# A new attention order, the tail of a turn laid among the next turn's projections, five turns per pass of TensorE's loop, and a unit's transposed result in bank 7

### What does this kernel compute?

```python
x = _layernorm(x + _L0_attn_ref(x, ...))   # linear attention with decay: 8 heads of 64, phi = elu + 1, sigmoid gate
x = _layernorm(x + _L0_ffn_ref(x, ...))    # token shift, sigmoid(r) * (relu(k)**2 @ W_v)
x = _layernorm(x + _L1_attn_ref(x, ...))   # softmax attention: 16 query heads of 16, 4 key and value heads
x = _layernorm(x + _L1_ffn_ref(x, ...))    # 256 -> 1024 -> 256, with a sine of the hidden value

# _L1_attn_ref
scores = jnp.einsum('bghnd,bhsd->bghns', q, k)
attn = jax.nn.softmax(scores / SCALE, axis=-1)
out = jnp.einsum('bghns,bhsd->bghnd', attn, v)
return out @ Wo + bo
```

### What was edited?

The table `ATTENTION` is written anew. The steps from the last unit's last values on (`TAIL`) are taken out of the end of the turn and laid among the next turn's transposes and first projections by `across_turns`; each engine now runs a list of (turn, step) pairs. TensorE's loop has 3 passes of 5 turns each in place of 15 passes of one; ACT, POOL and DVE keep 15 passes, and each of them closes after the loop with the tail of the last turn. The transpose `tr` of a unit's result goes to bank 7 in place of a bank of the maxima. The copy `O_T` moves from the buffer of the transposed input to `r5`. The fillers behind `xt` and in the tail are gone, and two stand in the first row of the table, in bank 7. ACT has two added activations of one column, one with Sin at `("pv", 1)` and one with Exp at `("w2", 1, 1)`. The diff, with the repeated loop lines of ACT and POOL left out:

```diff
     def project(h):
         if h == 0:
             o.extend(("xt", h, k) for k in range(KD))
-            o.append(("idle", "xt", 2))
             o.extend([("nb_last", 6), ("nb_last", 7)])
         for p in range(NP0):
             o.extend([("q", h, p), ("k", h, p)])
...
 ATTENTION = (
-    "NslmsOmssm smssmVsmV smsVsmVsm smsVsmsV",
-    "smsmsVmsVmo ssVmVsmtlsTdm ssmVsmsVm ssmVsmsVm",
-    "ssmVsmsVmo ssmVmssmV smsVTsdmsVm ssmVsmsVm",
-    "stlVsmsVmsmo ssmVsmsVTd smVssmVsm smsVsmsVm",
-    "ssmVsmsVmot slsTdmVmssmV smsasmVmsVm ssmVmssmV",
-    "smsVamsVoms smswsmstVlVm ssmVsmsTVd smsVmsVsm",
-    "swsmVssmVom sTsdmVmVmsms smsmsVtsnV slwssVsV",
-    "ssVsVos sTsVssdV snwssVsV ssnVssVVVoiTidaawnwniwnw",
+    "lsmNsOismsi smsVsmsVm ssmVsmsVm ssmsmVsmV",
+    "smsVmsVoms sTdmsVmsVmst slmssmVsmV smVssmVms",
+    "smVmVmossmTsd smsmVsmVsm smsVmssmV smsVtlsmsVm",
+    "ssmVssmVmo ssTdmsVmsVm ssVmssmV smsVmssmV",
+    "smsVsmVotls sTdmsVmssVm ssmVsmsVm ssmVmssmV",
+    "smsVamssmVom ssTdamsmVsmwtlVm ssVmssmVm sVmssVmsw",
+    "smsVsmVosnmT sdmsmsVmsVm ssmsVtlsV sVsswsV",
+    "ssVsVos sTdssVsVn ssVsVs swssVsVnVVoTdaawnwnwnw",
 )
@@ -176,7 +177,7 @@
         "a": [("at", h, k) for h in range(2) for k in range(KD)],
         "w": [("wo", t) for t in range(NT)], "n": [("nb", 3, t) for t in range(NT - 2)],
         "N": [("nb", 2, 7)], "O": [("out", 1)],
-        "i": [("idle", "ot", 1), ("idle", "dv", 1), ("idle", "at", 1)],
+        "i": [("idle", "av", 1), ("idle", "av", 1)],
     }
     o = []
     for row in ATTENTION:
@@ -218,6 +219,44 @@
 WEIGHT = {"h0": 0.52, "h": 0.52, "w20": 0.82, "w2p": 0.82, "w2": 0.82}
+TAIL = ("av", NU - 1, TT - 1, 0)
+def across_turns(order):
+    cut = order.index(TAIL)
+    head, tail = list(order[:cut]), list(order[cut:])
+    o = []
+    def new(*keys):
+        for key in keys:
+            head.remove(key)
+            o.append((0, key))
+    def old(*keys):
+        for key in keys:
+            tail.remove(key)
+            o.append((-1, key))
+    last = NU - 1
+    new(("xt", 0, 0), ("xt", 0, 1))
+    old(("av", last, TT - 1, 0), ("av", last, TT - 1, 1), ("ot", last), ("dv", last))
+    new(("q", 0, 0))
+    old(("tr", last))
+    new(("k", 0, 0))
+    old(("at", 1, 0), ("at", 1, 1))
+    new(("g", 0, 0))
+    old(("wo", TT), ("nb", 3, TT - 1))
+    new(("init",), ("v", 0, 0))
+    old(("wo", TT + 1), ("nb", 3, TT))
+    new(("q", 0, 1))
+    old(("wo", TT + 2), ("nb", 3, TT + 1))
+    new(("k", 0, 1))
+    old(("wo", TT + 3))
+    assert not tail, tail
+    return o + [(0, key) for key in head]
...
             elif k == "mx":
                 subs = [(key + (r,), [MX_BANKS[(m + r) % 3]]) for r in range(2)]
                 m += 2
-            elif k in ("mt", "tr", "at", "wo"):
+            elif k == "tr":
+                subs = [(key, [7])]
+            elif k in ("mt", "at", "wo"):
                 subs = [(key, [MX_BANKS[m % 3]])]
                 m += 1
...
     late = [("nb_last", 6), ("nb_last", 7)] + feed_forward_order() + [("nb", 2, 7), ("out", 1)]
     orders = {"first": [key for key in order if key not in late], "loop": order, "last": late}
     plans, uses, uses_pre, uses_late = plan_banks(orders)
+    across = across_turns(order)
+    first = [key for key in orders["first"] if key in order[:order.index(TAIL)]]
+    tail = order[order.index(TAIL):]
+    def runs(i, entries):
+        for shift, run in groupby(entries, lambda entry: entry[0]):
+            yield Turn(i if shift == 0 else i - 1, "loop"), [key for _, key in run]
     ctx = ExitStack()
     with ctx:
...
         x0T = nc.alloc_sbuf_tensor_at("x0_high", [P, KD, HALF], F32R, offset=r_b_at)
         x0T_low = nc.alloc_sbuf_tensor_at("x0_low_part", [P, KD, HALF], F32R, offset=r_b_at + 4 * KD * HALF)
         x2T = r_b[:, :].rearrange("p (k n) -> p k n", k=KD)
-        O_T = r_b[:, 0:HALF]
         r1, r1_view = arena("r1", 8192)
         Qs = r1[:, 0:2048].rearrange("p (a n) -> p a n", a=NP0)
         KT = r1[:, 2048:4096].rearrange("p (a n) -> p a n", a=NP0)
@@ -433,6 +482,7 @@
         f_s = r4[:, 2048:3072].rearrange("p (s n) -> p s n", s=2)
         f_z = r4[:, 3072:4096].rearrange("p (s n) -> p s n", s=2)
         r5 = sb("r5", [P, 1024])
+        O_T = r5[:, 0:HALF]
         yT = r5[:, :].rearrange("p (s n) -> p s n", s=2)
         sig = r5[:, 0:512].rearrange("p (s n) -> p s n", s=2)
...
                         _, h, m = key
                         (src,) = full(act, b, key)
                         a(q_parts[:, 0, m, h * HALF:(h + 1) * HALF], src, ACT.Identity, bias=bq[:, m:m + 1]).then_inc(S["part1"], 1)
+                    elif key in (("pv", 1), ("w2", 1, 1)):
+                        a(cols[:, 60:61], minus_half, ACT.Sin if k == "pv" else ACT.Exp)
                     elif k == "pk":
                         g = key[1]
...
                         v.tensor_scalar((xs if key[1] < 2 else xf)[:, n % 8, :], ln_x[:, n % 2, :], ln_s[:, n % 2, 6:7], ln_s[:, n % 2, 8:9],
                                         ALU.subtract, ALU.mult).then_inc(S["ln_done"], 1)
-            def until(keys):
-                i = keys.index(("dv", NU - 2)) + 1
-                return keys[:i], keys[i:]
-            head, tail = until(order)
-            turn(Turn(0, "first"), until(orders["first"])[0])
+            def until(entries):
+                i = entries.index((0, ("dv", NU - 2))) + 1
+                return entries[:i], entries[i:]
+            begin, rest = until(across)
+            rest = [key for _, key in rest]
+            turn(Turn(0, "first"), first[:first.index(("dv", NU - 2)) + 1])
             with dve.Fori(1, NB) as i:
-                turn(Turn(i - 1, "loop"), tail)
-                turn(Turn(i, "loop"), head)
+                turn(Turn(i - 1, "loop"), rest)
+                for b, keys in runs(i, begin):
+                    turn(b, keys)
+            turn(Turn(NB - 1, "loop"), rest)
             turn(Turn(NB - 1, "loop"), tail)
             turn(Turn(NB, "last"), orders["last"])
...
                         flip(key, [attn[:, h * TT + t, kd * P:(kd + 1) * P] for t in range(TT)])
                     elif k == "idle":
+                        if key[1] == "av":
+                            take(pe, b, ("ot", 0))
                         for _ in range(key[2]):
-                            mm(bank[3], ident[:], w_f2[:, 0:2, :].rearrange("p a n -> p (a n)"), start=True, stop=True)
+                            mm(bank[7 if key[1] == "av" else 3], ident[:], w_f2[:, 0:2, :].rearrange("p a n -> p (a n)"), start=True, stop=True)
                     elif k in ("g", "v"):
                         _, h, t = key
...
                         if k == "w2":
                             last.then_inc(fills(whole), 1)
-            turn(Turn(0, "first"))
-            with pe.Fori(1, NB) as i:
-                turn(Turn(i, "loop"))
-            turn(Turn(NB, "last"))
+            turn(Turn(0, "first"), first)
+            with pe.Fori(0, (NB - 1) // PE_TURNS) as i:
+                for j in range(PE_TURNS):
+                    for b, keys in runs(i * PE_TURNS + (j + 1), across):
+                        turn(b, keys)
+            turn(Turn(NB - 1, "loop"), tail)
+            turn(Turn(NB, "last"), orders["last"])
 INPUTS = {
```

More of the change, by code:

```diff
@@ L1 @@
 from contextlib import ExitStack
+from itertools import groupby
 from typing import NamedTuple
@@ L30 @@
 MX_START = 2
+PE_TURNS = 5
 KROWS = 3 * HD
@@ L679, in _, with turn @@
                     g.sem_inc(filled[x], n)
-            def turn(b):
-                for key in orders[b.part]:
+            def turn(b, keys):
+                for key in keys:
                     k = key[0]
@@ L726, in turn @@
                         g.tensor_tensor(f_n[:, i % 2, :], f_w[:, i % 2, :], f_n[:, i % 2, :], ALU.subtract).then_inc(S["fr"], 1)
-            turn(Turn(0, "first"))
+            turn(Turn(0, "first"), first)
             with pool.Fori(1, NB) as i:
-                turn(Turn(i, "loop"))
-            turn(Turn(NB, "last"))
+                for b, keys in runs(i, across):
+                    turn(b, keys)
+            turn(Turn(NB - 1, "loop"), tail)
+            turn(Turn(NB, "last"), orders["last"])
         @block.scalar
```

### What does the profiler show before the change?

The page is one execution under the profiler, slowest core; times in us unless marked ns, Lnnn a source line. Parts: engine busy times, 40 slices in busy tenths (PEclk is TensorE's granted clock), DMA queues, the critical chain, the costliest instruction groups (busy, mean ns, idle before and its releaser), DMA issues.

```text
span 6930.0 us, 119693 instructions
## 1 busy us (share of the span) xinstructions
PE 6450.3 (93%) x35616; PEld 3558.6 (51%) x35616; DVE 4890.8 (71%) x9803; ACT 3678.5 (53%) x4903; POOL 1217.8 (18%) x1826
## 2 busy tenths in 40 slices
PE   6899999999999999999999999999999999999998
PEld 5355373553735537364363644636446374553744
DVE  4867668676685766857668576785867858677585
ACT  3453735537455374554745447464464645647356
POOL 1013021130211303012030120301203022130212
PEclk9899999999999999999999999999999999999999
DMA  1202011020110201102011020110201103011020
GB/s 47 50 8 43 19 30 31 8 44 21 31 26 8 47 18 31 26 8 47 18 31 27 8 52 13 32 26 8 56 8 31 28 6 56 9 31 28 15 47 8
DMA packets 144380, 187.41 MB, mean 27 GB/s; under 512 B 32736, under 2 KB 76768, under 8 KB 143712
## 3 DMA queue, kind: packets, MB, share of 16 engines
q1 hardware_dynamic: 143712, 179.00, 13.7%
HBM read 124.38 MB, written 50.33 MB: 25 GB/s over the span
## 4 chain that ended last, share of the span: by engine, by line
PE 52%; issue 28%; POOL 9%; DVE 6%; ACT 3%; POOLq 0%; SPq 0%; DVEq 0%; ACTq 0%; DMA 0%
PE banks L1166 15%; PE bank L1380 13%; PE banks L1368 6%; PE bank L1348 6%; POOL r L726 4%; PE bank L1166 4%; DVE neg L1077 4%; PE bank L1279 3%; POOL ln_s L709 2%; PE banks L1177 2%; ACT r L846 2%; PE bank L1277 1%; PE bank L1177 1%; POOL xs L715 1%; POOL xf L720 1%
## 5 line engine op out<-in xcount | busy, mean ns | idle before, releaser
L846 ACT ACTIVATE r<-banks 128x1024 f32<-128x1024 f32 x2048 | 1991.0, 1024 | 464.1 <-PE banks L1368 460.7
L1077 DVE TENSOR_REDUCE neg<-bank 128x1 f32<-128x512 f32 x2560 | 1645.5, 685 | 349.8 <-PE bank L1348 332.5
L1380 PE MATMUL bank<-r,v_aug 128*32 128x512 f32 x8192 | 1112.8, 619 | 5.5 <-ACT r L846 5.5
L1069 DVE TENSOR_REDUCE neg<-bank 128x1 f32<-128x1024 f32 x768 | 919.6, 1219 | 139.5 <-PE bank L1348 132.6
L707 POOL TENSOR_TENSOR ln_s<-ln_s,cols 128x1 f32<-128x1 f32 x512 | 128.3, 251 | 3741.4 <-DVE ln_s L943 3741.4
L1412 PE MATMUL banks<-w_f,r 128*128 128x256 f32 x2048 | 566.2, 403 | 31.6 <-DVE r L1124 18.4
L1399 PE MATMUL banks<-r_a,w_f 128*128 128x512 f32 x1024 | 531.0, 628 | 33.3 <-DVE r L1124 32.9
L1412 PEld LDWEIGHTS banks<-w_f,r 128*128 128x128 f32 x2048 | 351.4, 189 | 187.7 <-issue 96.6
L726 POOL TENSOR_TENSOR r<-r 128x512 f32<-128x512 f32 x256 | 326.4, 1275 | 509.1 <-DVE r L1115 508.5
L701 POOL TENSOR_TENSOR r<-r 128x256 f32<-128x256 f32 x256 | 198.2, 774 | 1158.8 <-DVE r L1014 1158.8
L1348 PE MATMUL bank<-k_stack,q_own 48*128 48x512 f32 x1024 | 272.8, 529 | 78.5 <-DVE m_parts L1085 44.8
(11 more groups left out here) (171 smaller groups left out, 11516.3 us busy)
## 6 DMA issues: line engine op xcount, KB each, us to landing
q_scratch<-q_parts SPq DMA_DIRECT2D x64, 512.0 KB, 4.3
q_first<-q_scratch SPq DMA_DIRECT2D x192, 128.0 KB, 4.4
q_second<-q_scratch SPq DMA_DIRECT2D x192, 128.0 KB, 5.9
q_own<-q_scratch SPq DMA_DIRECT2D x192, 128.0 KB, 7.1
q_late<-q_scratch SPq DMA_DIRECT2D x192, 128.0 KB, 6.4
xs<-x SPq DMA_DIRECT2D x64, 256.0 KB, 2.8
out<-xf SPq DMA_DIRECT2D x32, 512.0 KB, 3.0
w_f<-W SPq DMA_DIRECT2D x2, 1024.0 KB, 9.0
```

The costliest lines, as they stand in the source:

```text
L846: a(probs[:, 4 * (c % 2) + h, :], ps03[:, lo:lo + 2, :].rearrange("p a n -> p (a n)"), ACT.Exp, scale=1.0 / HD ** 0.5).then_inc(S["p"], 1)
L1069: last = v.tensor_reduce(neg[:, u % 2, n:n + 1], ps47[:, lo:lo + 2, :].rearrange("p a n -> p (a n)"), AX.X, ALU.max, negate=True).then_inc ...
L1077: v.tensor_reduce(neg2[:, n, r:r + 1], src, AX.X, ALU.max, negate=True).then_inc(S["mx"], 1)
L1380: last = mm(bank[7][32 * h:32 * h + 32, :], v_aug[:, TT * r + c, u % KV, :], probs[:, 4 * (c % 2) + h, r * HALF:(r + 1) * HALF], start=(c ...
```

### How fast was the old version?

| | |
|---|---|
| median of 3 runs | 6919.18 us (6907.77 to 6922.21) |
| the profiled execution's own time | 6931.77 us |
| its span in the profile | 6930.0 us |
| its mean granted clock of TensorE | 0.979 |
| PE busy | 6450.3 us, 93% |
| DVE busy | 4890.8 us, 71% |
| ACT busy | 3678.5 us, 53% |
| POOL busy | 1217.8 us, 18% |

### What happened to the run time?

New time over old: 0.986, so faster.

| | before | after |
|---|---|---|
| median | 6920.69 us (4 runs) | 6822.15 us (4 runs, 6819.61 to 6824.82) |
| ratio to before | | 0.986, 95% interval 0.9843 to 0.9878 |
| span of the profiled execution | 6930.0 us | 6818.8 us |
| mean granted clock of TensorE (PE) | 0.979 | 0.987 |
| PE busy | 6450.3 us | 6381.9 us |

A forecast was written before the change was run, and what follows sets the result against it. TensorE, busy 93% of the span, was taken to bound the kernel. From 6919 us, 90 at the boundaries and 64 at the start of attention come off and 32 for bank 7 is added: 6797 us, range 6735 to 6865.

The forecast's parts named there:

- 64 us gained at the start of attention: Start of attention: earlier low part of the maxima and two fillers restore the clock, 4 us in each of 16 turns.
- 32 us lost to bank 7: Attention units: the next unit's values wait for the division in bank 7, 0.5 us at four units, 2 us a turn.
- The boundary term: Between turns: interleaving the tail, dropping fillers and fewer jumps gain 6.0 us at each of 15 boundaries, 90 us.
- The jump back of the loop: Turn boundary: 2.6 us of TensorE's waits are the loop's jump, which stays at only one boundary in five.
- PE waits only at two places of each turn: Where the change acts, TensorE waits only at the turn boundary and at the start of attention, where 2.1 us.
- The way to a slower time: Each turn: TensorE waits 12 us longer for maxima, exponentials and bank 7, 192 us, giving 6957 us; slower chance 0.05.

### Why the prediction held in sum, and which steps of it missed

The forecast was 6797 us, in a range of 6735 to 6865, made of 90 us gained at the turn boundaries, 64 us gained at the start of attention and 32 us lost to bank 7. The kernel took 6822.15 us. The likeliest value was 25 us too low. The boundary term was right in its mechanism and too small; the other two were mis-sized by nearly all that they are.

**The main cause: the turn boundary, 109 of the 111 us between the two traces.** At the end of a turn the last unit's result goes through a chain (copy, transpose, division, transposes, copies, projections), each step waiting for ACT or DVE, and the next turn's input then had its own. Interleaved, nearly every step finds its operand ready while PE does projections. The 15 stretches of PE from the last unit's value products to the start of the next recurrence took 743.1 us before and 633.9 after. With the tail left whole, the old fillers kept in it and all else as changed, the kernel took 6909.07 us, and the boundaries in the trace were 86 us longer. By medians that is 87 us of the 98.5 gained; by ratios, 1.0006 against 0.986, it is 1.5% of the time, about 100 us. With TensorE's loop back at one turn per pass it took 6854.11 us, 32 us more.

The two effects are not independent parts of one sum. With the tail interleaved, going from one turn per pass to five is worth 668.1 - 633.9 = 34 us in the boundaries. With the tail whole and fillers the traces give 743.1 - 720.2 = 23 us, but the medians show none of it: 6909.07 us against 6905.68 for the kernel before, measured beside it. The traced execution of the kernel before took 6931.77 us, 26 us above that median, so this 23 is not secured.

**The boundary term, 90 us: right in mechanism, too small.** It measured 109 us in the traces; as these stand 13 us further apart than the medians, some 97 to 109. The step took a boundary of 15.5 us, counted 7.6 us of it as work, left 1.9 us for remaining jumps and waits, and so saved 6.0 us. Its mis-sized part is the work. The busy times of PE's groups there, fillers included, add up to 14.1 us, but they overlap, as one product starts before the last has ended: as a stretch PE was busy for 11.91 of 15.48 us.

```profile
3430.80:3446.28 15.48, 11.91 (x50) 7.42 (x47) 7.86 (x25) 2.88 (x5) 3.45 (x9) 0.90 0.15 39
```

So 3.6 us were idle and 6.5 us fillers, 10.1 us in place of 7.9, and the work took some 5.4 us. The boundary at this place became 8.7 us shorter (50.50 to 41.79 us). Over all 15 it was 7.3 us each, as the boundary read was one of nine before in which the clock fell (50.2 to 50.8 us long); the other six took 47.2 to 49.1 us. What remained was also less than 1.9 us: waits for the new input and its low part were 13.1 us over the whole run (4.3 us for the load, 8.8 for the low part) and two jumps 4.4 us, together 1.2 us per boundary. Part of the 109 is clock: 15 boundaries had 30.7 us at 1.2 GHz before and 6.8 after, 24 us fewer, worth at most 12.

The jump back of the loop came out as forecast: 33.5 us over 14 of them before, 4.4 us over two after, 30.2 us over 14 with one turn per pass. The Trainium skill, in "Runtime: NRT & Kernel Launch", section "Instruction fetch mechanics", says that a taken branch to a target outside the two pages held stops the engine until the target page has been fetched. The trace agrees in that each jump back costs TensorE some 2.2 to 2.4 us on average here; it does not show the fetch itself as the cause.

**The start of attention, 64 us gained: missed.** The step took a stretch of 11.2 us with a granted clock of 0.54 and said that an earlier low part of the transposed maxima and two fillers would bring most of it back. The wait did fall (from 2.1 to 0.8 us in the turn that was read, from 32.0 to 12.4 us over all of attention) and attention's time at the lower clock fell from 196 to 99 us, but all of attention gained only 5.5 us. The fillers are themselves PE time, 52.7 us in 32 places, since they run mostly in the slow stretch (918 ns mean for a product that takes 592 at full clock). Time at half the clock is worth at most half: 97 us fewer are at most 48 us. And of the waits only 15 us went, 168.7 to 153.4 us of idle time in attention: those for the start and for the maxima fell (98.9 to 68.2 us for the latter), while waits for exponentials rose from 6.9 to 24.8 us, and waits for the division (11.7) and for ACT's copies (7.0) came in. Together that is 48 + 15 - 53, at most some 10 us. The forecast had also said that PE waits only at two places of each turn; attention alone had 290 waits for maxima before, the 98.9 us.

Without the two fillers the kernel took 6827.59 us, 5 us more by medians and 17 by ratios, inside the intervals, with 160 us at the lower clock: in these runs they about pay for themselves. With the attention table of before and the transpose back among the maxima's banks, under the new boundary, it took 6834.32 us, its attention stretches 2548.3 us against 2549.2, with 182 us at the lower clock. The whole new table is thus worth nothing that can be measured in the attention it rearranges. ACT's two added activations, which draw the table load out of the start of attention, stayed in every run and were never taken out alone; the attention of the old table with them is 6.4 us shorter than before, which is within what such stretches vary.

**Bank 7, 32 us lost: missed.** The step charged 0.5 us at four units of each turn. The trace has 11.7 us over 45 waits, none above 0.3 us, and with the transpose back among the maxima's banks the kernel took 6830.4 us, which is no faster. The likely reason, argued and not shown, is that the table leaves enough products between transpose and values, and that the three banks of the maxima are freer for it.

That the misses offset each other is luck: for attention and bank 7 together 64 - 32 = 32 us were forecast and 5.5 measured, and the boundary gave 7 to 19 us more than its 90. Without the charge for bank 7 the same sum would have been 6765 us, 57 too low, though still inside the range.

**The way to a slower time**, that the new order makes PE wait 12 us longer in each turn, did not come: PE's idle time in attention went from 10.5 to 9.6 us a turn.

**What the prediction had not thought of: the interleaving also replaces the fillers.** With the tail whole and without fillers the kernel took 6935.16 us, more than the kernel before. Its boundaries have 102 us at 1.2 GHz; 16 output projection products take 6.32 us behind three waits of about 1 us, where 3.9 us is the time at full clock. With the fillers it is 10 us at the lower clock and 21 us less in the boundaries. The Trainium skill, in "TensorE: Matmul & The Clock Gate", section "HAM oscillation — how this bites in real kernels", counts the extra time of a stretch at the lower clock as half of it, which would be an estimate of 48 us for the 96 us at the lower clock that the run without fillers has beyond the changed kernel's. The trace agrees: on the same products PE is busy for 40.8 us longer in its boundaries.

Left open: why the clock falls in more turns of the last feed-forward, untouched in its order, in the traces with the old table and with the transpose in the shared banks (91.0 and 88.4 us at the lower level against 67.9), which makes these stretches 10 us longer in all.

### What carries over to other kernels?

Where an engine works at 93% and much of the rest of its time sits at the seam of a loop, take the seam apart: put the serial tail of one turn between independent products of the next, and count the fillers that this makes superfluous and the clock that it holds as part of the gain. Do not count the work there by adding up busy times of groups, as these overlap; take the busy time of the stretch. A filler is worth placing only where it costs less time than the slow clock it prevents; one that itself runs slow about breaks even. Charge a new wait from the trace's distribution of work between producer and consumer, and expect that time gained on one engine in the middle of a balanced stage comes back as waits for the others.

### What did the runs show of the hardware?

With the tail whole and without fillers, TensorE's clock fell to the lower level after two waits of only about 1 us each, 0.91 and 1.01 us, with 4 short transposes between them and 8 behind; it stayed there for 6.8 us, and 16 products, behind a third wait of 0.79 us, took 6.32 in place of 3.9 us.

A jump back over one turn of TensorE's list (some 2,200 products) cost 2.2 us on average with one turn per pass in the changed kernel and 2.4 us in the kernel before (1.2 to 2.9); over five turns it cost 2.2 us. In the kernel before the clock fell in nine of the eleven boundaries with a jump of 2.5 us or more and in none of the three with 1.2 to 1.4 us. In the run with one turn per pass it fell in all 14 with a jump, and in the boundary shown the 24 products behind it took 4.64 us where they otherwise take 3.01 (1.77 + 2.87 against 1.09 + 1.92). Saving jumps therefore saved a little more than their own time: 12 fewer were worth 34 us in the boundaries, against 26 us of their waits (30.2 - 4.4).
